# Transposing on VectorE in squares of 32 instead of on TensorE, in an attention and FFN block with adapters

**Profiler page.** How to read it: one execution, slowest core, us unless ns; L and a number is a source line. 1 busy time by engine, 2 the same in 40 slices (tenths; PEclk the granted TensorE clock), 3 DMA queues, 4 the chain that set the end, 5 groups by cost and what they waited for, 6 DMA issues and landing times.

```text
span 1704.4 us, 35146 instructions
## 1 busy us (share of the span) xinstructions
PE 1669.9 (98%) x12506; PEld 1487.4 (87%) x12506; DVE 845.7 (50%) x1650; ACT 669.0 (39%) x1276; POOL 385.1 (23%) x266
## 2 busy tenths in 40 slices
PE   6999999999999999999999999999999999999999
PEld 6999999998888888887788877788889999999998
DVE  5878888873333333335777777611112332333342
ACT  4676767663343333434555555412112121111110
POOL 0020404042112321133333333311212221111110
PEclk9999999999999999999999999999999999999999
DMA  8886767662223232234344333343435536333341
GB/s 245 264 290 211 242 214 243 212 194 99 105 98 111 99 118 95 107 111 137 117 132 146 111 111 119 110 156 125 168 132 135 145 104 125 95 110 113 91 123 51
DMA packets 176067, 243.46 MB, mean 143 GB/s; under 512 B 86492, under 2 KB 102876, under 8 KB 175460
## 3 DMA queue, kind: packets, MB, share of 16 engines
q1 hardware_dynamic: 175972, 242.15, 45.2%
HBM read 178.90 MB, written 63.20 MB: 142 GB/s over the span
## 4 chain that ended last, share of the span: by engine, by line
PE 94%; DMA 3%; ACT 1%; issue 1%; DVE 1%; SPq 0%; ACTq 0%; DVEq 0%
PE acc L806 56%; PE acc L665 14%; PE wps L806 7%; PE xps L922 2%; PE xps L644 2%; PE xps L791 2%; PE xps L905 2%; PE xps L780 2%; PE xps L736 2%; PE wps L711 2%; DMA x_in<-in_x 2%; PE wps L644 1%; DMA wc_raw<-in_L_cond_weight 1%; PE wps L654 1%; PE xps L727 1%
## 5 line engine op out<-in xcount | busy, mean ns | idle before, releaser
L806 PE MATMUL acc<-w_hi,act_hi 128*128 128x512 f32 (+1 forms) x1280 | 499.1, 390 | 3.5 <-DVE c_sum L1189 1.4
L806 PE MATMUL acc<-w_lo,act_hi 128*128 128x512 f32 (+1 forms) x1280 | 488.9, 382 | 0.0
L806 PE MATMUL acc<-w_hi,act_lo 128*128 128x512 f32 (+1 forms) x1280 | 488.6, 382 | 0.0
L1441 POOL TENSOR_TENSOR act_lo<-act_raw,act_hi 128x1024 fp32r<-128x1024 f32 x91 | 229.5, 2522 | 777.5 <-ACT act_hi L1007 777.5
L665 PE MATMUL acc<-wc,x_st 128*128 x2048 | 307.6, 297 | 1.4 <-DVE wc L1160 0.7
L806 PEld LDWEIGHTS acc<-w_hi,act_hi 128*128 128x128 f32 x1280 | 241.2, 188 | 51.1 <-issue 6.2
L806 PEld LDWEIGHTS acc<-w_hi,act_lo 128*128 128x128 f32 x1280 | 241.0, 188 | 45.7
L806 PEld LDWEIGHTS acc<-w_lo,act_hi 128*128 128x128 f32 x1280 | 241.4, 189 | 42.1
L665 PEld LDWEIGHTS acc<-wc,x_st 128*128 128x128 f32 x2048 | 268.1, 189 | 7.6 <-issue 3.5
L1275 DVE TENSOR_SCALAR nat<-acc 128x512 f32<-128x512 f32 x64 | 44.3, 692 | 246.7 <-PE acc L806 246.7
L1435 POOL TENSOR_TENSOR c_sum<-c_sum,c_part 128x256 f32<-128x256 f32 x64 | 69.3, 1083 | 309.0 <-DVE c_sum L1189 309.0
(11 more groups left out here) (152 smaller groups left out, 2426.7 us busy)
## 6 DMA issues: line engine op xcount, KB each, us to landing
wc_raw<-in_L_cond_weight SPq DMA_DIRECT2D x128, 256.0 KB, 4.2
x_tr<-xT_d SPq DMA_DIRECT2D x96, 256.0 KB, 3.4
act_raw<-cT_d SPq DMA_DIRECT2D x48, 512.0 KB, 3.9
gl_st<-g_d SPq DMA_DIRECT2D x64, 136.5 KB, 2.7
x_in<-in_x SPq DMA_DIRECT2D x32, 256.0 KB, 4.7
xT_d<-x_tr SPq DMA_DIRECT2D x32, 256.0 KB, 3.9
cT_d<-cT_sb SPq DMA_DIRECT2D x64, 128.0 KB, 3.6
w_raw<-in_L_attn_w_qkv SPq DMA_DIRECT2D x16, 512.0 KB
```

What stands on the lines that cost most here:

```text
L806: last = nc.tensor.matmul(dst, a[:, u, k, :], w[:, k, cols], start=(k == 0 and n == 0), stop=(close and k == KC - 1 and n == 2))
L1441: nc.gpsimd.tensor_tensor(act_lo[:, u, :, :], act_raw[:, u, :, :], act_hi[:, u, :, :].bitcast(F32), ALU.subtract).then_inc(act_lo_ready[u], 1)
```

**Starting point.**

| what | value |
|---|---|
| time, median of 3 | 1706.96 us |
| profiled execution | 1706.21 us, span 1704.4 us |
| TensorE / VectorE / ScalarE / GpSimd busy | 98% / 50% / 39% / 23% |
| DMA | 176067 packets, 243.46 MB, 45.2% of 16 engines' span |
| of these packets under 512 B | 86492 |
| loads of q, k (512 KB each), issue to landing | 5.0, 6.1 us |
| load of x1 turned (512 KB), issue to landing | 4.7 us |
| granted TensorE clock, mean | 0.996 |

**Task.**

```python
c = einsum('bsi,boi->bso', x, w_cond[ids_expert])             # first layer
q, k, v = split(clip(einsum('bsd,ed->bse', c, w_qkv), -8, 8), 3, axis=-1)
q = layer_norm(q, q_w, q_b); k = layer_norm(k, k_w, k_b)       # over 1024 features
# 32 heads of 32 features; causal, with a bias linear in the distance
probs = softmax(where(causal, q @ k.T * 32**-0.5 + bias, -inf))
x1 = x + (probs @ v) @ w_out.T
r = x1 @ w_base.T + b_base + (x1 @ A[ids_lora].T) @ B[ids_lora].T
# last layer, with low-rank parts of rank 8, 16, 32 or 64, chosen per token by a gate
out = x1 + r @ w_ffn.T + b_ffn + weight * ((r @ A_f[:rank].T) @ B_f[:, :rank].T)
```

**Patch.** VectorE's transpose turns each 32 x 32 square in its place; the places of the squares are put right by DMA. For q, k and x1 the squares are turned in `nat` and stored as they are, and the load of the turned tile puts each square in its place, in four DMAs of 32 partitions with runs of 128 bytes. For the weights of K, V and the last layer (not its block of the gate) the load comes first, in four such DMAs, and VectorE then turns the squares from SBUF to PSUM. The transposes of v's attention, of the output weights and of the first layer stay on TensorE. Scale and shift of the layer norm move from eight ScalarE activations to two VectorE operations on the turned squares. Their columns are now loaded in 16 DMAs in the middle of the first layer, not in four at the start; the wait for the ids and one load of x are also placed otherwise.

```diff
-    tr_d = {Q: dram("qT_d", True), K: dram("kT_d", True), V: dram("attT_d", True),
-            O: dram("x1T_d", True)}
+    tr_d = {Q: dram("qT_d", False), K: dram("kT_d", False), V: dram("attT_d", True),
+            O: dram("x1T_d", False)}
...
 # over_phases
                 main(p, 0, 0, 0)
-                prep(p, 0)
                 if p != Q:
                     tail(p - 1, NT - 1, PAIRS - 1, 1)
+                prep(p, 0)
...
 # SyncE
-                for n, col in enumerate((q_w, q_b, k_w, k_b)):
-                    sp.dma_start(ln_cols[:, n, :], col.rearrange("(k p) -> p k", p=P)).then_inc(cols_in, 16)
+            def load_columns(n):
+                    for a in range(NB):
+                        sp.dma_start(ln_cols[a * SQ:(a + 1) * SQ, n, :],
+                                     (q_w, q_b, k_w, k_b)[n].rearrange("(m j) -> j m", j=SQ)).then_inc(cols_in, 16)
+            def load_squares(dst, rows, loaded):
+                for b, part in enumerate(rows):
+                    sp.dma_start(dst[b * SQ:(b + 1) * SQ, :].rearrange("i (k a j) -> i k a j", k=KC, a=NB), part).then_inc(loaded, 16)
...
+                if 0 <= i - 3 * NT < 4:
+                    load_columns(i - 3 * NT)
...
 # load_w
-                    sp.dma_start(w_raw[:, :], w_rows[p][bass.ds(b * P, P), :]).then_inc(w_loaded, 16)
+                    squares = w_rows[p][bass.ds(b * P, P), :].rearrange("(a i) (k b j) -> b i k a j", i=SQ, k=KC, j=SQ)
+                    load_squares(w_raw[:, :], [squares[n, :, :, :, :] for n in range(NB)], w_loaded)
...
+                if p == F:
+                    load_squares(act_raw[:, u, :, :].rearrange("p k n -> p (k n)"), turned_tile(tr_d[O], t), act_loaded[u])
+                    return
...
+            def turned_tile(src, t):
+                squares = src[bass.ds(t, 1), :, :].rearrange("o (a j) (k b i) -> b j (o k) a i", j=SQ, k=KC, i=SQ)
+                return [squares[n, :, :, :, :] for n in range(NB)]
...
 # load_qk
-                    sp.dma_start(aux[:, n, :], src[bass.ds(t, 1), :, :, :].rearrange("a p k n -> p (a k n)")).then_inc(loaded, 16)
+                    load_squares(aux[:, n, :], turned_tile(src, t), loaded)
...
 # TensorE
-                turn_w(p + 1, b)
+                if p == V or isinstance(b, int) and b == KC:
+                    turn_w(p + 1, b)
...
-                for k in range(KC):
-                    last = nc.tensor.transpose(xps[(a, b)[k // 4]][:, k % 4 * P:(k % 4 + 1) * P], nat[:, u, k * P:(k + 1) * P], ident[:, :])
-                last.then_inc(turned[u], 1)
...
 # ScalarE
-                if p in (Q, K):
-                    for k in range(KC):
-                        last = nc.scalar.activation(tr_sb[:, u, k, :], xps[2 * u + k // 4][:, k % 4 * P:(k % 4 + 1) * P], ACT.Identity,
-                                                    scale=ln_cols[:, 2 * p, k:k + 1], bias=ln_cols[:, 2 * p + 1, k:k + 1])
...
 # VectorE
+            def turn_out(p, i, u):
+                dve.wait_ge(tr_stored[u], 16 * uses(p, i) + 1)
+                nc.vector.transpose(tr_sb[:, u, :, :].rearrange("p k n -> p (k n)"), nat[:, u, :]).then_inc(turned[u], 1)
...
+            def turn_w(p, b):
+                dve.wait_ge(w_loaded, 16 * loads(p, b))
+                for h in range(2):
+                    dve.wait_ge(w_lo_ready[h], blocks(p, b))
+                    nc.vector.transpose(wps[h][:, :], w_raw[:, h * 512:(h + 1) * 512]).then_inc(w_turned[h], 1)
...
 # VectorE, main of Q and K, behind the normalization
+                    turn_out(p, i, u)
+                    squares = tr_sb[:, u, :, :].rearrange("p k (b i) -> p (k b) i", i=SQ)
+                    for n, op in enumerate((ALU.mult, ALU.add)):
+                        dve.wait_ge(turned[u] if n == 0 else ln_scaled, (uses(p, i) + 2) if n == 0 else NT * p + t + 1)
+                        col = ln_cols[:, 2 * p + n, :].unsqueeze(2).to_broadcast([P, KC * NB, SQ])
+                        nc.vector.tensor_tensor(squares, squares, col, op).then_inc(tr_ready[u] if n else ln_scaled, 1)
...
 # VectorE, main of O, behind the residual
+                    turn_out(p, i, u)
...
             def prep(p, b):
+                if p != V and not (isinstance(b, int) and b == KC):
+                    turn_w(p + 1, b)
                 split_w(p + 1, b)
```

More of the change, by code:

```diff
@@ L45, in adaln_attention_ffn @@
     HC = KC // 2
+    SQ = 32
+    NB = P // SQ
     PASSES = 2 * QUARTERS
@@ L104, in adaln_attention_ffn @@
         ids_pack = sb("ids_pack", [1, B // PACK], I32)
-        ln_cols = sb("ln_cols", [P, 4, KC])
+        ln_cols = sb("ln_cols", [P, 4, KC * NB])
         eps_col = sb("eps_col", [P, 1])
@@ L211, in adaln_attention_ffn @@
         acc_free = [sem(f"acc_free{c}") for c in range(3)]
-        stats_step, var_ready, std_ready = (sem(n) for n in ("stats_step", "var_ready", "std_ready"))
+        stats_step, var_ready, std_ready, ln_scaled = (sem(n) for n in ("stats_step", "var_ready", "std_ready", "ln_scaled"))
         nat_ready, turned, tr_ready, tr_stored = (sem2(n) for n in ("nat_ready", "turned", "tr_ready", "tr_stored"))
@@ L344, in acts_in @@
             adapters = sum(t % 2 == u and t <= last for t in ADAPTER_TILES)
-            return 16 * (uses(p, i) + 1 + (P // RANK - 1) * adapters)
+            return 16 * (uses(p, i) + 1 + (P // RANK - 1) * adapters + ((NB - 1) * (i + 1) if p == F else 0))
         def blocks(p, b):
@@ L354, in loads @@
         def loads(p, b):
-            if p < O:
-                return KC * (p - 1) + b + 1
-            return KC * (p - 1) + 4 * (b + 1) if p == O else KC * (p + 2) + b + 1
+            return 4 * blocks(p, b) + (1 if isinstance(b, int) and b == KC else 4)
         block = ctx.enter_context(nc.Block())
@@ L368, in _ @@
             sp.dma_start(ids_sb[0:1, B:2 * B], ids_lora.rearrange("(a n) -> a n", a=1)).then_inc(ids_in, 16)
-            with nc.allow_non_contiguous_dma(reason="layer norm weights by column"):
-                for n, col in enumerate((q_w, q_b, k_w, k_b)):
-                    sp.dma_start(ln_cols[:, n, :], col.rearrange("(k p) -> p k", p=P)).then_inc(cols_in, 16)
+            def load_columns(n):
+                with nc.allow_non_contiguous_dma(reason="layer norm weights by square"):
+                    for a in range(NB):
[4 more added lines that the diff above has]
+                    sp.dma_start(dst[b * SQ:(b + 1) * SQ, :].rearrange("i (k a j) -> i k a j", k=KC, a=NB), part).then_inc(loaded, 16)
             def load_block(g):
@@ L587, in tail @@
                 sp.wait_ge(tr_ready[u], uses(p, i) + 2)
-                sp.dma_start(tr_d[p][bass.ds(t, 1), :, :, :].rearrange("a p k n -> p (a k n)"),
-                               tr_sb[:, 1 if p == V else u, :, :].rearrange("p k n -> p (k n)")).then_inc(tr_stored[u], 16)
+                dst = (tr_d[p][bass.ds(t, 1), :, :, :].rearrange("a p k n -> p (a k n)") if p == V
+                       else tr_d[p][bass.ds(t, 1), :, :].rearrange("a p d -> p (a d)"))
+                sp.dma_start(dst, tr_sb[:, 1 if p == V else u, :, :].rearrange("p k n -> p (k n)")).then_inc(tr_stored[u], 16)
             def tail_last(t, i, u):
@@ L600, in _ @@
                 load_block(g)
+                if g == NT - 1:
+                    load_x(3)
             for i in range(2):
                 store_xT(i)
-            load_x(3)
             over_steps(step, nothing)
@@ L623, in _ @@
             pe.wait_ge(ident_ready, 2)
-            pe.wait_ge(ids_in, 32)
             def turn_x(i):
@@ L690, in _ @@
             word = pe.alloc_register("word")
-            pe.wait_ge(ids_packed, PACK)
-            packs = [pe.value_load(ids_pack[0:1, n:n + 1], min_val=0, max_val=E ** PACK - 1) for n in range(B // PACK)]
             for g in range(NT):
@@ L696, in _ @@
                     turn_x((g - NT // 2) // 2)
+                if g == NT // 2:
+                    pe.wait_ge(ids_packed, PACK)
+                    packs = [pe.value_load(ids_pack[0:1, n:n + 1], min_val=0, max_val=E ** PACK - 1) for n in range(B // PACK)]
             over_steps(step, turn_c)
@@ L762, in scores_all @@
             def scores_all(t, i, u):
-                pe.wait_ge(q_loaded, 16 * t + 16)
-                pe.wait_ge(k_loaded, 16 * t + 16)
+                pe.wait_ge(q_loaded, 16 * NB * (t + 1))
+                pe.wait_ge(k_loaded, 16 * NB * (t + 1))
                 if isinstance(t, int) and t == 0:
@@ L887, in prep @@
             def prep(p, b):
-                if p == Q and isinstance(b, int) and b == 0:
-                    for w in range(2):
-                        pe.wait_ge(cT_ready[w], QUARTERS * PAIRS + 1)
-                turn_w(p + 1, b)
+                if p == V or isinstance(b, int) and b == KC:
+                    turn_w(p + 1, b)
             def tail(p, t, i, u):
@@ L912, in tail @@
                         weigh_v(g)
-                    return
-                a, b = 2 * u, 2 * u + 1
-                if p in (Q, K):
```

(46 more changed lines are left out.)

**After the run.** Run time went up by 1.6%.

The kernel takes 1734.77 us (1731.09 to 1737.12, 4 runs) after the change and 1706.36 us before on the same chip: a ratio of 1.0161, interval 1.0141 to 1.0181. It is slower by 28 us, where 1663 us was forecast.

The account below looks back on a forecast made before the run. The prediction took TensorE, busy 98% of the span, to bound the kernel: 1707 - 63 (transposes) - 5 (start) + 21 (waits in q and k) + 3 (column loads) = 1663 us, range 1640 to 1693 us.

Parts of the forecast that it names:

- The gain: TensorE's queue, whole kernel: 72 sets of eight transposes at 0.87 us go away, 62.7 us, all on the path.
- the loads of short runs: Last layer's and attention's loads: most of a tile's time to land, so nothing was counted for them.
- The waits in q and k: While Q and K are computed, TensorE waits 1.3 to 1.4 us in 16 of 32 tiles, 21 us in all.
- 11.5 us for TensorE's tile: In Q and K, TensorE now needs only 48 x 0.239 = 11.5 us for its tile.
- The column loads: Middle of the first stage: the column loads placed there may cost 3 us.
- 5 us of gain: At the start: column loads no longer ahead of the first weights, and x load issued earlier; 5 us for both.
- The rival named: VectorE's transpose under half the assumed rate, 16 waits about 5 us each, q/k loads late: about 1725 us; slower-by-over-0.5% chance 0.07.

**Why the prediction was wrong.**

**The main cause of the measured time is the order of SyncE's queue in the phase of the output projection.** There each residual tile of x, which must be added before an accumulator comes free, is loaded behind the next weight block of the last layer. That load waits until the block before it is turned. TensorE did this right after its tile; VectorE does it after the residual add and its own transpose of x1. The wait ends 4.0 us after the tile instead of 1.0 us, four loads with runs of 128 bytes stand in front instead of one, and the residual is added 15.6 us after the tile before it instead of 9.25 us. TensorE's next tile lasts 11.1 us. The phase took 217.0 us instead of 185.2, where its transposes alone should have made it some 19 us shorter: that is 51 of the 72 us between forecast and measurement. With only the weight load put behind the residual's load the phase took 171.8 us, and the kernel 1689 us instead of 1735 us.

- **The gain was right in kind and too large.** The prediction counted 72 sets of eight transposes at 0.87 us, 62.7 us (the product is 62.6). In the phases of q and k, whose share of that is 42 us, TensorE's busy time fell by 35 us, from 386.0 to 351.1 us at a clock of 1.00 in both, once ScalarE's order had been changed. With three orders changed (the weight load behind the residual's, ScalarE's split ahead of its weight copy, the column loads spread) the kernel took 1657.0 us, 0.9701 of the time before. That this is close to the forecast of 1663 us is luck in part: the waits that the forecast counted are mostly gone there, and the gain is smaller.
- **The step that failed: it looked for returns only in the phases of q and k, and counted nothing for the loads of short runs because each has most of a tile to land.** For the output projection its count makes the 15 tiles and 7 blocks within the stretch pure gain, 19 us; measured were 32 us more. That the load itself has time enough is true, but what stands behind it in the queue has not. SyncE issues nothing behind its wait for the turned block, and that wait now ends 4.0 us after the add of x1 instead of 1.0 us. Its length does not matter: with whole rows turned by TensorE it was still 96.9 us in 6 times, and TensorE had no wait for the residual.
- **Two parts make it up.** With the weights loaded by whole rows but still turned on VectorE (which leaves out putting their squares in place) the phase took 196.7 us; with them also turned by TensorE again, 173.4 us. So of some 44 us, 20 went with the short runs and 23 with the wait for VectorE. The short runs cost this only while their loads stand ahead of the residual's: with the order changed and the short runs kept, the phase took 171.8 us.
- **The waits in q and k were forecast rightly in kind and too small in effect.** VectorE's chain of statistics, normalization, transpose, scale, shift and weight block does hold ScalarE, and with it the split of the next activations. The prediction had 1.3 to 1.4 us in 16 of 32 tiles, 21 us; 13 waits of up to 2.0 us are seen, 23.0 us. (It took 11.5 us for TensorE's tile; 11.1 us were measured, and a shorter tile waits longer.) But the phases, which should have gained 42 us less 21, gained 1.8 us. Besides the waits the granted clock fell, to a mean of 0.98 over 385 us: worth about 8 us more (TensorE was busy 358.8 us, and 351.1 us at a clock of 1.00). With the split ahead of the weight copy they took 362.0 us instead of 384.0, at a clock of 1.00. The rest of the gap of 19 us is, within a microsecond or two, the gain of 35 us where 42 were counted, and 3.2 us of two stops in TensorE's queue for which the profile shows no cause.
- **The column loads were underestimated: 3 us against 11.4 us.** Sixteen loads in runs of 4 bytes in four steps in a row held SyncE, up to 4.16 us for one issue, and TensorE waited for what stood behind: steps 48 to 56 of the first layer took 32.8 us instead of 21.4. With one load in every fourth step nothing shows of their cost: the eight steps took 21.4 us again, and the kernel 1726 us. At the start, the prediction counted 5 us of gain, nearly right: the first product of the first layer came 2.5 us earlier (24.8 us instead of 27.3), and that of step 48 came 4.2 us earlier (163.3 us instead of 167.5).
- **The rival named was not what happened.** It was a transpose on VectorE at less than half the rate assumed, with the loads of q and k late in attention. VectorE's transpose of 128x1024 took 1.25 us, as estimated; it was the place of the transpose in the queues, not its rate, that cost the time. The loads of q and k were not late: attention's stretch became 11.4 us shorter, which is more than the transposes that left it; the clock (0.99 before, 1.00 after) and fewer waits (7.4 and 2.6 us) are part of that, and the rest was not followed.

TensorE's granted clock made each wait dearer. In the output projection its mean was 0.91 over 203 us, with 9 waits of up to 5.2 us for the residual add, and 1.00 before. The lower level is 1.2 GHz, half of 2.4: TensorE was busy for 172.4 us of this stretch, and for 158.0 us with as many products at a clock of 0.99, when the weight load was moved behind the residual's. So the clock cost about 14 us and the idle time itself 31 us. The Trainium skill (TensorE: Matmul & The Clock Gate, section "HAM oscillation — how this bites in real kernels") describes waits for DMA between short bursts of products that let the clock fall each time. The trace agrees, though the stretches of products here are longer, a tile or a pair of tiles: the product behind the 5.24 us wait took 0.80 us instead of 0.40, and the mean granted clock from 1158.1 to 1165.0 us, around it, was 0.51.

The Trainium skill (DMA: Bandwidth & Descriptors, section "Anatomy of one DMA — SWDGE (gpsimd) path") says, of another issue path, that DMA engines do not wait on semaphores: the issuing sequencer does, before dispatch. These runs fit that for SyncE: in one pair of tiles the residual's load was issued 4.87 us behind the end of the wait and not before, and the same loads in another order took 45 us less in the phase (171.8 and 217.0 us).

**What to carry to other kernels.**

When work moves to another engine, follow every semaphore that it signals, above all into the DMA-issuing queue: list what stands behind the wait, and compare the moment at which that is needed with the new moment of its issue. An engine at 59% busy can still be late, if the next engine in the chain has a more urgent task queued behind it; put the urgent task (the next activations, the residual) ahead of the block that is needed many tiles later. And spread loads with very short runs over time where the queue also feeds a tight pipeline.

**What the runs showed of the hardware that was not expected.**

- The issue of a load takes the queue a time that does not go by its bytes: 0.33 us for 512 KB of the last layer's weights in whole rows, 0.58 to 0.95 us for each 128 KB of them in runs of 128 bytes, and 0.43 to 4.16 us for 4 KB in runs of 4 bytes when four follow each other, but a median of 0.43 us when they are apart (one of 16 took 1.67 us). Nor does it go by the load alone: the residual's 512 KB took 0.35 us before the change and 1.07 us in the run whose only edit loads the last layer's weights by whole rows.
- 397340 packets under 512 B instead of 86492, for the same bytes, raised the DMA queue's share of the engines' span only from 45.2% to 52.6%; at 0.53 DMA share in the output projection, with the weight load behind the residual's, TensorE ran without idle time.
- VectorE's transpose by squares of 32 takes 1245 ns for 128x1024 f32 from SBUF to SBUF and 703 ns for 128x512 from SBUF to PSUM, against 0.87 us in TensorE's queue for eight full 128x128 transposes.
